# Five smoothing spreads of a graph network, from a loop of stages to one stage with two sets of parts

## The edit

The loop of five stages becomes one stage, `steps`, that holds all five steps without a loop. `parts` and `scaled` are there twice, one set for even and one for odd steps. VectorE ends a group of rows of one step and then at once scales and splits the same rows for the next step. The split takes the upper half of an f32 word as a part (`high`), where before the copy rounded: VectorE subtracts it without waiting for ScalarE's copy. TensorE takes each of the first seven destination blocks over the first four groups (20 source blocks), then the last two groups for all seven, then passes the conditional for rare counts, and then takes the other 18 blocks.

```diff
--- before.py
+++ after.py
@@ -2881,7 +2881,130 @@
                     sp.wait_ge(s_extra, 16 * len(more))
 
 
-def third_part(nc, m, x, h, tmp, spread):
+def steps(nc, m, ps, C, dinv, many, left, h, spare, start, count):
+
+
+
+    GROUPS = Spread.ENDS
+    NG, AHEAD, EARLY = len(GROUPS), Spread.AHEAD, 4
+    parts = m.sb("steps_parts", [P, 2, NB, 3, H], BF16)
+    scaled = m.sb("steps_scaled", [P, 2, NB, H])
+    rest = spare[:, 0:10, :].rearrange("p (i b) f -> p i b f", i=2)
+    left.room(m, "steps")
+    of = lambda v, bs: v[:, bs[0]:bs[-1] + 1, :]
+    part = lambda t, bs, n: parts[:, t % 2, bs[0]:bs[-1] + 1, n, :]
+    LS = len(Left.SEMS)
+    with stage(nc, "steps", "scaled", "rest", "upper", "last", "summed", "added", "step", "more",
+               *[f"{k}_{t}" for t in range(count) for k in Left.SEMS]) as (
+            block, s_scaled, s_rest, s_upper, s_last, s_summed, s_added, s_step, s_more, *sems):
+        of_step = [sems[LS * t:LS * t + LS] for t in range(count)]
+
+        @block.scalar
+        def _(act):
+            for t in range(count):
+                for n, bs in enumerate(GROUPS):
+                    x = NG * t + n
+                    act.wait_ge(s_scaled, x + 1)
+                    if t >= 2:
+                        act.wait_ge(s_summed, NB * (t - 1))
+                    act.copy(part(t, bs, 0), high(of(scaled[:, t % 2], bs))).then_inc(s_upper, 1)
+                    act.wait_ge(s_rest, x + 1)
+                    act.copy(part(t, bs, 1), high(rest[:, x % 2, 0:len(bs), :])).then_inc(s_upper, 1)
+
+        @block.vector
+        def _(dve):
+            link = Link(dve, s_step)
+
+            def split_rows(t, n):
+                x, bs = NG * t + n, GROUPS[n]
+                o, r = of(scaled[:, t % 2], bs), rest[:, x % 2, 0:len(bs), :]
+                dve.tensor_tensor(o, of(h, bs), bc(dinv[:, bs[0]:bs[-1] + 1], H), ALU.mult).then_inc(s_scaled, 1)
+                dve.wait_ge(s_scaled, x + 1)
+                if x >= 2:
+                    dve.wait_ge(s_upper, 2 * (x - 1))
+                dve.tensor_tensor(r, o, high(o), ALU.subtract).then_inc(s_rest, 1)
+                dve.wait_ge(s_rest, x + 1)
+                if t >= 2:
+                    dve.wait_ge(s_summed, NB * (t - 1))
+                dve.tensor_tensor(part(t, bs, 2), r, high(r), ALU.subtract).then_inc(s_last, 1)
+
+            def rarely(t):
+                with needed(dve, many):
+                    with dve.Fori(0, NB) as d:
+                        o = scaled[:, t % 2, bass.ds(d, 1), :].rearrange("p o f -> p (o f)")
+                        dve.wait_ge(of_step[t][Left.RING], d * NB + (NB + Left.RING))
+                        for k in range(3):
+                            dve.tensor_tensor(o, o, ps[:, 7, H * k:H * k + H], ALU.add).then_inc(s_more, 1)
+                            dve.wait_ge(s_more, d * 3 + (3 * NB * t + k + 1))
+                        dve.sem_inc(of_step[t][-1], 1)
+
+            def end(t, n):
+                bs = GROUPS[n]
+                for d in bs:
+                    y = NB * t + d
+                    dve.wait_ge(s_summed, y + 1)
+                    dve.tensor_reduce(h[:, d, :], ps[:, y % AHEAD, 0:3 * H].rearrange("p (k f) -> p f k", f=H), AX, ALU.add
+                                      ).then_inc(s_added, 1)
+                dve.wait_ge(s_added, NB * t + bs[-1] + 1)
+                o = of(h, bs)
+                link(dve.tensor_tensor(o, o, of(scaled[:, t % 2], bs), ALU.add))
+                link(dve.tensor_tensor(o, o, bc(dinv[:, bs[0]:bs[-1] + 1], H), ALU.mult))
+                link(dve.scalar_tensor_tensor(o, o, 0.2, of(start, bs), ALU.mult, ALU.add))
+            for n in range(NG):
+                split_rows(0, n)
+            for t in range(count):
+                dve.wait_ge(s_last, NG * (t + 1))
+                dve.wait_ge(s_upper, 2 * NG * (t + 1))
+                rarely(t)
+                for n in range(NG):
+                    end(t, n)
+                    if t + 1 < count:
+                        split_rows(t + 1, n)
+
+        @block.tensor
+        def _(pe):
+            def rows(t):
+                return lambda s: parts[:, t % 2, s].rearrange("p k f -> p (k f)")
+
+            def product(t, s, d):
+                return pe.matmul(ps[:, (NB * t + d) % AHEAD, 0:3 * H], C[:, s, P * d:P * d + P], rows(t)(s), start=(s == 0),
+                                 stop=(s == NB - 1))
+
+            def split_is(t, n):
+                pe.wait_ge(s_last, NG * t + n + 1)
+                pe.wait_ge(s_upper, 2 * (NG * t + n + 1))
+            for t in range(count):
+                for d in range(AHEAD):
+                    if t:
+                        pe.wait_ge(s_added, NB * t + d - AHEAD + 1)
+                    for n in range(EARLY):
+                        if d == 0:
+                            split_is(t, n)
+                        for s in GROUPS[n]:
+                            product(t, s, d)
+                for n in range(EARLY, NG):
+                    split_is(t, n)
+                    for d in range(AHEAD):
+                        for s in GROUPS[n]:
+                            ins = product(t, s, d)
+                        if n == NG - 1:
+                            ins.then_inc(s_summed, 1)
+                with needed(pe, many):
+                    left.products(pe, ps[:, 7, 0:3 * H], rows(t), *of_step[t])
+                for d in range(AHEAD, NB):
+                    pe.wait_ge(s_added, NB * t + d - AHEAD + 1)
+                    for s in range(NB):
+                        ins = product(t, s, d)
+                    ins.then_inc(s_summed, 1)
+
+        @block.sync
+        def _(sp):
+            for t in range(count):
+                with needed(sp, many):
+                    left.load(sp, *of_step[t])
+
+
+def third_part(nc, ps, x, h, tmp, C, dinv, many, left):
 
     with ExitStack() as ctx:
         t = Memory(nc, ctx)
@@ -2891,8 +3014,7 @@
             @block.vector
             def _(dve):
                 dve.tensor_scalar(start[:], h[:], 0.8, None, ALU.mult)
-        with nc.Fori(0, 5):
-            spread("step", h[:], h[:], start[:])
+        steps(nc, t, ps, C, dinv, many, left, h, tmp, start[:], 5)
         with stage(nc, "res2", "step") as (block, step):
             @block.vector
             def _(dve):
@@ -3321,7 +3443,7 @@
             recount(nc, c, Memory(nc, ctx), ps, lists, list1, spill_at, ncold[:], trips, C, flat_nodes, over_dram, many)
     degrees(nc, c, m, ps, C, dinv, many, again, left, flat_nodes)
     spread = Spread(nc, c, ps, C, dinv, many, left)
-    third_part(nc, m, x, h, tmp, spread)
+    third_part(nc, ps, x, h, tmp, C, dinv, many, left)
     fourth_part(nc, c, m, ps, a, x, h, tmp, flat_nodes, spread)
     with stage(nc, "result") as (block,):
         @block.sync
```

## The computation

```python
x, src, dst, ... = inputs                      # 3125 nodes of 48 values, 100000 edges
h = jnp.maximum(_layernorm(x, axis=-1), 0.0)
x = x + _L0_gnn_ref(h, ...)                    # first part: attention over the edges
...
x = x + _L1_gnn_ref(h, edge_weight1, src, dst) # second part: softmax over the edges
h = jnp.maximum(_layernorm(x, axis=-1), 0.0)
x = x + _L2_gnn_ref(h, edge_index)             # third part: the five smoothing spreads
h = jnp.maximum(_layernorm(x, axis=-1), 0.0)
x = x + _L3_gnn_ref(h, edge_index, ...)        # fourth part: graph convolutions

def _L2_gnn_ref(x, edge_index):
    K = 5
    ALPHA = 0.8
    ...
    deg = jax.ops.segment_sum(jnp.ones(row.shape, x.dtype), col, num_segments=n)
    dinv = jnp.where(deg > 0, jax.lax.rsqrt(deg), jnp.zeros((), x.dtype))
    w = dinv[row] * dinv[col]

    def step(h, _):
        m = jax.ops.segment_sum(w[:, None] * h[row], col, num_segments=n)
        h = (1.0 - ALPHA) * m + ALPHA * x
        return (h, None)
    h, _ = jax.lax.scan(step, x, None, length=K)
    return h
```

## Where the time went without the edit

| What | us |
|---|---|
| Median of 3 runs | 6586.82 |
| Lowest and highest | 6575.41, 6589.66 |
| Profiled execution, its own time | 6603.59 |
| Span of the profiled execution | 6601.9 |
| TensorE matmuls busy | 4418.1 |
| VectorE busy | 3850.4 |
| ScalarE busy | 2246.9 |
| GpSimd busy | 2646.8 |

### One profiled run, no edit

How to read it: one execution, slowest core, us unless ns; L and a number is a source line. 1 busy time by engine, 2 the same in 40 slices (tenths; PEclk the granted TensorE clock), 3 DMA queues, 4 the chain that set the end, 5 groups by cost and what they waited for, 6 DMA issues and landing times. The chain is left out here.

```text
span 6601.9 us, 186739 instructions
## 1 busy us (share of the span) xinstructions
PE 4418.1 (67%) x79340; PEld 3666.1 (56%) x79424; DVE 3850.4 (58%) x7907; ACT 2246.9 (34%) x7717; POOL 2646.8 (40%) x2702
## 2 busy tenths in 40 slices
PE   4555555653266656994897599669837746778677
PEld 2333333332265545883887488658825644777577
DVE  5444444443499976774776577567748336435244
ACT  2122112210266643553454355435520325000311
POOL 1544554455366644661565266336630330000000
PEclk8555555555589978995999699789968877888687
DMA  8111111111467744432342344143324525000000
GB/s 306 46 44 46 45 47 44 46 47 45 116 187 200 202 111 153 151 139 77 140 151 97 108 151 149 51 155 147 143 35 113 203 84 169 1 7 3 3 2 10
DMA packets 488150, 656.32 MB, mean 99 GB/s; under 512 B 316480, under 2 KB 370372, under 8 KB 484117
## 3 DMA queue, kind: packets, MB, share of 16 engines
q1 hardware_dynamic: 444629, 594.02, 28.1%
q0 software_dynamic: 33856, 48.44, 3.0%
q10 hardware_dynamic: 8832, 1.97, 0.2%
HBM read 464.16 MB, written 180.09 MB: 98 GB/s over the span
## 5 line engine op out<-in xcount | busy, mean ns | idle before, releaser
L296 POOL DMA_INDIRECT edges<-sb_bk_rec,sb_bk_pos x782 | 762.4, 975 | 826.5 <-DVE sb_bk_rec L493 602.2
L1675 ACT ACTIVATE sb_at_val<-banks,sb_at_prob 128x49 f32<-128x49 f32 x3800 | 773.5, 325 | 518.6 <-PE banks L1615 505.3
L1714 DVE TENSOR_REDUCE sb_at_tops<-banks 128x1 f32<-128x512 f32 x1000 | 625.8, 658 | 326.6 <-PE banks L1595 304.4
L1571 PE MATMUL banks<-sb_near,sb_at_hotT_d 128*128 128x49 bf16 x11100 | 616.6, 185 | 132.0 <-DMA sb_at_hotT_d<-rows_dst_t 65.4
L1529 POOL TENSOR_TENSOR sb_at_key<-sb_at_key,sb_at_attr 128x400 f32<-128x400 f32 (+1 forms) x400 | 370.9, 928 | 711.8 <-ACT sb_at_key L1659 622.2
L1573 PE MATMUL banks<-sb_queryp,sb_at_hotT_s 128*128 128x49 bf16 x11400 | 632.7, 186 | 13.5 <-issue 13.4
L1571 PEld LDWEIGHTS banks<-sb_near,sb_at_hotT_d 128*128 128x128 fp8e4 x11100 | 566.2, 96 | 131.7 <-DMA sb_at_hotT_d<-rows_dst_t 66.1
L1573 PEld LDWEIGHTS banks<-sb_queryp,sb_at_hotT_s 128*128 128x128 fp8e4 x11400 | 564.5, 96 | 20.4 <-issue 20.0
L1592 PE MATMUL banks<-sb_at_hotT_s,sb_off 128*128 128x512 fp8e4 x1000 | 374.8, 375 | 110.7 <-DVE sb_at_tops L1714 110.6
L1536 POOL TENSOR_TENSOR sb_at_val<-sb_at_val 128x490 f32<-128x490 f32 (+1 forms) x400 | 387.2, 968 | 65.5 <-ACT sb_at_val L1675 64.3
L1538 POOL TENSOR_TENSOR sb_at_val<-sb_at_val 128x490 f32<-128x490 f32 (+1 forms) x400 | 386.1, 965 | 31.3
(11 more groups left out here) (676 smaller groups left out, 10666.0 us busy)
## 6 DMA issues: line engine op xcount, KB each, us to landing
sb_at_attr<-attr SPq DMA_DIRECT2D x100, 760.0 KB, 7.2
sb_at_hotT_s<-rows_src_t SPq DMA_DIRECT2D x100, 608.0 KB
sb_at_hot_s<-rows_src SPq DMA_DIRECT2D x100, 608.0 KB, 8.6
sb_at_hotT_d<-rows_dst_t SPq DMA_DIRECT2D x100, 592.0 KB
edges<-sb_pad SPq DMA_DIRECT2D x95, 460.0 KB
sb_gt_rec<-edges SPq DMA_DIRECT2D x25, 1748.0 KB
sb_we_hotT<-rows_dst_t SPq DMA_DIRECT2D x52, 592.0 KB, 3.8
attr<-sb_gt_rec SPq DMA_DIRECT2D x25, 760.0 KB, 12.9
```

The source lines that it names most:

```text
L296: pool.indirect_dma_start(list1, bass.IndirectOffsetOnAxis(pos[:, t:t + 1], 0), rec[:, k, j, :], None).then_inc(sent[k], 16)
L1571: pe.matmul(ps[:, 0, H1 * j:H1 * j + H1], where, what, start=(n == 0), stop=(n == 2))
L1675: ins = act.mul(val[:, v % VB, j, 0, :], ps[:, 5, H1 * j:H1 * j + H1], prob[:, i % 2, k:k + 1])
L1714: dve.tensor_reduce(tops[:, i % 2, g:g + 1], ps[:, 3 + x % 2, 0:P * len(RG[g])], AX, ALU.max).then_inc(s_top, 1)
```

## Timing with the edit

The edit hardly moved the run time (-0.47%).

The changed kernel took 6555.89 us (median of 6 runs, 6543.21 to 6559.18); the kernel before, on the same chip, 6588.24 us (6568.93 to 6595.34). The ratio is 0.9953 with a 95% interval of 0.9936 to 0.9969: 0.5% faster, 20 to 42 us. Executions of one kernel differ by up to 26 us here, so sizes are read from the rows of the third part itself, each from one trace.

What follows compares the result with a forecast made beforehand. The third part's five spreads were taken as bound by TensorE and what stands between them. 47.5 + 4 x 39.9 + 2.7 = 209.8 us, 22.5 us less than before, gave 6564 us, in 6552 to 6580 us.

Steps and rivals of the forecast that it cites:

- no idle gap and no clock drop at four boundaries: Third part, between its five spreads: TensorE runs on, 140 matmuls (8.7 us) needing only the first four groups, split early.
- TensorE's conditional costs 0.87 us a step: Rare-count conditional between TensorE's seventh and eighth block: estimated to idle TensorE 0.87 us, as VectorE's did; 39.9 us a step.
- the first step takes 47.5 us: First spread of the third part: four groups ready only after some 6.5 us; with cold clock and conditional 47.5 us.
- the end behind the last product: End of the third part's last step: 2.7 us in the sum for end and barrier.
- The feared way to a slower kernel: TensorE's conditional stops it 5.16 us plus 3.0 us low clock each step: 41 against 27 us won, 6601 us; slower 0.05.

## Afterwards

### Why the prediction was right about the direction and short on the size

**The main cause.** The rows of the next step are now scaled and split while TensorE still multiplies the old step's last blocks, so TensorE runs through the boundaries. Before, it idled 5.16 us at each of four boundaries (the old step's last sum, the ending operations, the barrier, the first split) and then ran at half clock for a while. TensorE's timeline of the kernel before, steps two to five:

```profile
5682.22 41.70 PE L2856 MATMUL banks<-sb_step_parts,sb_C 128*128 128x144 bf16 x625 [5.17 <-DVE sb_step_parts L2806]
5729.08 40.51 PE L2856 MATMUL banks<-sb_step_parts,sb_C 128*128 128x144 bf16 x625 [5.16 <-DVE sb_step_parts L2806]
5774.75 41.52 PE L2856 MATMUL banks<-sb_step_parts,sb_C 128*128 128x144 bf16 x625 [5.17 <-DVE sb_step_parts L2806]
5821.43 42.05 PE L2856 MATMUL banks<-sb_step_parts,sb_C 128*128 128x144 bf16 x625 [5.16 <-DVE sb_step_parts L2806]
```

So 625 products took 41.4 us on the mean. Now the steps follow each other by 39.06 us. That gives 4 x (5.16 + 2.4) = 30.2 us, and the first step gives 1.1 us back, since its last product ends 44.5 us behind the first scaling and not 43.5 us: 29.1 us, which is the 29.15 us between the two stretches, from the first step's first scaling to the sum behind the last step (232.35 and 203.20 us). The kernel as a whole went from 6588.24 to 6555.89 us, ratio 0.9953 (0.9936 to 0.9969). The medians thus moved by 32.35 us; the 3.2 us beyond the stretch are within the scatter of executions and tell nothing of the forecast's steps.

**That the overlap does it** was shown by taking it alone away. With five steps in one stage, without barriers and loop, but with each step's split behind the old step's end, TensorE idled 2.68 us and three times up to 0.73 us at a boundary, the low clock came back, and the stretch took 232.79 us, as long as before. That run kept the matmul order and the two sets of buffers of the change; no run takes either of these away, nor the new way of splitting, so their shares are not shown. Writing the loop of the kernel before out, with its five barriers kept, took 0.27 us off each gap, and the stretch was 231.64 us. The Trainium skill, page "Runtime: NRT & Kernel Launch", section "Instruction fetch mechanics", says that a taken branch to code outside the fetched window forces a fetch and stalls the engine; at this loop's end no more than 0.27 us of such a cost reached the path, and whether a fetch is part of it no run here shows.

**Step: no idle gap and no clock drop at four boundaries.** Right, and for the reason given, that the first four groups of the new step are split while the old step's last five blocks are still multiplied. One run of 3110 matmuls takes 195.75 us with the granted clock at 1.00 from 5627 us on. The share of the clock was shown by itself: spare matmuls in the gap of the kernel before left the chain as it was (5.2 us from one step's last product to the next step's first), cut TensorE's idle time to 1.4 us, kept the clock at 1.00 and brought the 625 products from 41.4 to 39.24 us; the stretch fell by 9.4 us to 222.99 us. So about a third of the gain is clock, two thirds is idle time.

**Step: TensorE's conditional costs 0.87 us a step.** Wrong, and the larger miss: 5 x 0.87 = 4.4 us of the sum that did not come. The price was that of VectorE's conditional in another stage, where VectorE waits for its own last operation and then loads the value and branches. TensorE's array saw none of it: steps follow at 39.06 us with one conditional in each, and with 85 more of them ahead of the other blocks the blocks still followed every 1.56 us. The array was busy without a gap, so the loading and branching must have gone on while matmuls issued earlier kept it busy; no row shows how long they took. The Trainium skill, page "TensorE: Matmul & The Clock Gate", in the table at its head, gives TensorE a queue of 64 instructions and VectorE one of 8. By that page, 64 instructions would be an estimated 32 pairs of weight load and matmul, at this trace's 62.5 ns some 2.0 us of work, more than the 0.87 us to be hidden; the trace agrees that it is hidden, and no run here shows the depth.

**Step: the first step takes 47.5 us.** Too long by 2.1 us beyond the conditional: it took 44.5 us to its last product. Its rows are split in groups of five blocks by three VectorE operations each, and the forecast had four groups ready after 6.5 us, 1.6 us a group. A group was ready every 1.21 us: its first operation starts 0.33 us behind the operation ahead of it, on which it does not depend, and only the two dependent ones start 0.44 us behind theirs. So the fourth group's matmuls began 5.0 us behind the first scaling, and the half clock cost at most 1.4 us of the long run (195.75 us against 3110 x 62.5 ns = 194.4 us), where the forecast's sum leaves 2 us for it.

**The sum.** Forecast was a gain of 22.5 us and a time of 6564 us, in 6552 to 6580 us; the stretch gained 29.15 us. The two terms above, the conditional and the first step, make 4.4 + 2.1 = 6.5 us of the 6.7 us between; the end behind the last product took 2.4 us, not 2.7 us. The feared way to a slower kernel, a conditional that stops TensorE as long as the old gap, did not occur at all.

### What to carry to other kernels

Where a step needs all of the step ahead, price the boundary as idle time plus the clock that the idle time takes from the next matmuls: here 5.16 and 2.4 us. Both went here with three things together: matmuls ordered so that the last rows to be made are the last to be needed, a second set of buffers, and the first rows made early, under the old step's matmuls. One stage without barriers, with that matmul order and both sets but with the rows made late, brought nothing (232.79 us against 232.35 us). Do not carry the price of a conditional from one engine to another: ask whether work that was issued ahead keeps the engine busy across it.

### What the hardware showed that was not expected

With 85 conditionals added to the five of the changed kernel, TensorE passed all 90 (a value loaded, a compare and a branch each) without a gap between its matmuls that the rows show: blocks of 25 matmuls followed every 1.56 us, and the granted clock, once it had risen in the first step, stayed at 1.00.

At the boundaries of the kernel before, 5.16 us of idle time brought the granted clock to 0.50 each time. With the rows split late, no gap was longer than 2.68 us, and the clock fell all the same: behind gaps of 2.68 and 0.73 us the first two sets of five matmuls took 0.47 us each, and behind another 0.73 us the third took 0.59 us, as the granted clock fell to 0.50. With spare matmuls on both sides, 1.38 us of idle time left it at 1.00.

How much a start from idle costs differs between executions of the same work: the long run of 3110 matmuls took 195.75 us in the changed kernel and 196.97 us with the conditionals added, and the 1.2 us between lie ahead of the first of these. From 4 to 8 us behind the first product the granted clock was 0.73 in the changed kernel and 0.50 in the other.
